# All steps of a group's scale in one slot, and the second pass and final scaling one slot sooner

## What was changed

P2 falls from 26 to 25 and P3 from 52 to 50, which also shifts the buffer counts and HEAD (22 to 21) derived from them. The steps of a scale, spread over two slots before, stand in one slot, at other places in the order of VectorE and TensorE. The first two tiles of the second pass issue `product1` twice.

```diff
--- before.py
+++ after.py
@@ -1402,8 +1402,8 @@
     x4_d, od, w1, w2, b2, BR = v["x4_d"], v["od"], v["w1"], v["w2"], v["b2"], v["BR"]
     K1 = CM + BR
     GN = QGROUPS * GT
-    P2 = GT + 5
-    P3 = P2 + 3 + GT + 2
+    P2 = GT + 4
+    P3 = P2 + 3 + GT + 1
     XR, YR, QR, FR, OR = 8, 3, P2 + 1, 6, P3 - P2 + 1
     HEAD = P2 - 4
     ONES = 3
@@ -1576,10 +1576,12 @@
                         elif step == 1:
                             dve.wait_ge(gam_row, i + 1)
                             reduce(gamma_top[:, k:k + 1], sm_ps[0:1, GROW:GROW + rows], axis=AX.X, op=ALU.max).then_inc(gam_top, 1)
-                        else:
+                        elif step == 2:
                             dve.wait_ge(gam_col, i + 1)
                             col = (scale1, scale2)[k][g % 2][:, 0:1]
                             ts(col, sm_ps[0:rows, GCOL:GCOL + 1], QEPS, None, ALU.add).then_inc(gam_s, 1)
+                        else:
+                            col = (scale1, scale2)[k][g % 2][:, 0:1]
                             dve.wait_ge(gam_s, 3 * i + 1)
                             nc.vector.reciprocal(col, col).then_inc(gam_s, 1)
                             dve.wait_ge(gam_s, 3 * i + 2)
@@ -1591,7 +1593,6 @@
                         wait(dve, s_o, n + 1)
                         reduce(top2[:, (n // GT) % 2, n % GT:n % GT + 1], o[:, n % OR, :], axis=AX.X, op=ALU.max,
                                apply_absolute_value=True).then_inc(s_top2, 1)
-                    largest(s - 1, 2)
                     n = s - 1
                     if has(n):
                         wait(dve, n_var, n + 1)
@@ -1614,17 +1615,19 @@
                         wait(dve, s_cut, n + 1)
                         dve.wait_ge(xf_in[n % FR], 16 * (n // FR + 1))
                         stt(o[:, n % OR, :], o[:, n % OR, :], -QCLIP, xf[:, n % FR, :], ALU.max, ALU.add).then_inc(s_fin, 1)
+                    largest(s, 1)
                     n = s - P2 - 1
                     if has(n):
                         wait(dve, s_hhi, n + 1)
                         wait(dve, s_out, n - 1)
                         stt(h_lo[n % 2][:, :, :], h[n % 2][:, 0:HB - 1, :], QCLIP, h_hi[n % 3][:, :, :], ALU.min, ALU.subtract).then_inc(s_hlo, 1)
+                    largest(s, 2)
                     n = s - 2
                     if has(n):
                         wait(dve, n_bc, n + 1)
                         wait(dve, s_ylo, n - YR + 1)
                         tt(y[n % YR][:, :], x4[:, n % XR, :], out_ps[0:CM, 0:T], ALU.mult).then_inc(n_y, 1)
-                    largest(s, 1)
+                    largest(s, 3)
 
             @block.tensor
             def _(pe):
@@ -1638,11 +1641,6 @@
                     return last
 
                 for s in SLOTS:
-                    for k, g, i in scaling(s - 1):
-                        rows = (128, C)[k]
-                        pe.wait_ge(gam_top, i + 1)
-                        mm(sm_ps[0:rows, GCOL:GCOL + 1], const("ones")[0:1, 0:rows], gamma_top[:, k:k + 1],
-                           start=True, stop=True).then_inc(gam_col, 1)
                     n = s - 1
                     if has(n):
                         wait(pe, n_sq, n + 1)
@@ -1670,10 +1668,22 @@
                         wait(pe, s_hcut, n + 1)
                         last = mm(out_ps[0:C, 0:T], v["w2_last"][:, :], h_cut[n % 2][:, :], start=False, stop=True)
                         last.then_inc(s_out, 1)
+                    for k, g, i in scaling(s):
+                        rows = (128, C)[k]
+                        pe.wait_ge(gam, i + 1)
+                        wait(pe, n_cp, s)
+                        turn(sm_ps[0:1, GROW:GROW + rows], gamma[0:rows, k:k + 1], ident[0:rows, 0:rows]).then_inc(gam_row, 1)
                     n = s - P2
                     if has(n):
                         wait(pe, s_h, n)
+                        if n < 2:
+                            product1(hid_ps, n)
                         product1(hid_ps, n).then_inc(s_hid, 1)
+                    for k, g, i in scaling(s):
+                        rows = (128, C)[k]
+                        pe.wait_ge(gam_top, i + 1)
+                        mm(sm_ps[0:rows, GCOL:GCOL + 1], const("ones")[0:1, 0:rows], gamma_top[:, k:k + 1],
+                           start=True, stop=True).then_inc(gam_col, 1)
                     n = s - 2
                     if has(n):
                         wait(pe, n_pw, n + 1)
@@ -1682,11 +1692,6 @@
                         for j in range(NCH):
                             last = turn(out_ps[0:CM, chunk(j)], root[n % 2][:, j:j + 1].to_broadcast([CH, CM]), ident[0:CH, 0:CH])
                         last.then_inc(n_bc, 1)
-                    for k, g, i in scaling(s):
-                        rows = (128, C)[k]
-                        pe.wait_ge(gam, i + 1)
-                        wait(pe, n_cp, s)
-                        turn(sm_ps[0:1, GROW:GROW + rows], gamma[0:rows, k:k + 1], ident[0:rows, 0:rows]).then_inc(gam_row, 1)
 
 
 _INS = ['x', 'L0_conv_dw_w0', 'L0_conv_dw_b0', 'L0_conv_dw_w1', 'L0_conv_dw_b1', 'L0_conv_ln1_g', 'L0_conv_ln1_b',
```

## The program it belongs to

```python
def _quantize_activations_groupwise(x):
    n = x.shape[0]
    gs = n // NUM_GROUPS
    xq = jnp.zeros_like(x)
    for g in range(NUM_GROUPS):
        ag = x[g * gs:(g + 1) * gs]
        gamma = jnp.max(jnp.abs(ag))
        xq = xq.at[g * gs:(g + 1) * gs].set(jnp.clip(ag * QB / (gamma + EPS), -QB + EPS, QB - EPS))
    return xq
def _bitlinear(x, W, b):
    Wb = _binarize_weights_groupwise(W)
    y = jnp.einsum('btc,oc->bto', x, Wb) + b
    return _quantize_activations_groupwise(y)
h = _bitlinear(x, W1, b1)
h = jax.nn.gelu(h, approximate=False)
out = _bitlinear(h, W2, b2)
...
t = t + _L1_ffn_ref(_ln_t(t), ...)
```

## Where the time went without the edit

| | us |
|---|---|
| median of three runs | 2394.25 |
| lowest, highest | 2378.2, 2399.98 |
| profiled execution, its own time | 2390.66 |
| its span | 2388.4 |
| PE busy in the span | 2105.2 (88%) |
| DVE busy | 1695.3 (71%) |
| ACT busy | 1315.4 (55%) |
| POOL busy | 1475.0 (62%) |

### Its profile

How to read it: one execution, slowest core, us unless ns; L and a number is a source line. 1 busy time by engine, 2 the same in 40 slices (tenths; PEclk the granted TensorE clock), 3 DMA queues, 4 the chain that set the end, 5 groups by cost and what they waited for, 6 DMA issues and landing times. The chain is left out here.

```text
span 2388.4 us, 38967 instructions
## 1 busy us (share of the span) xinstructions
PE 2105.2 (88%) x12006; PEld 1356.0 (57%) x12006; DVE 1695.3 (71%) x3131; ACT 1315.4 (55%) x1713; POOL 1475.0 (62%) x1195
## 2 busy tenths in 40 slices
PE   3275588999998999999999999999879999999984
PEld 2133355666665666666666666666546666666642
DVE  4675876777887767888765665654335678999988
ACT  0212244666564666665666666656412677776784
POOL 1354475767774777886665555544345678887942
PEclk9987599999998999999999999999969899999997
DMA  5555421133331223321111111111021112333335
GB/s 122 125 142 133 123 66 44 38 99 95 83 99 39 60 61 78 84 57 52 53 53 45 45 45 45 36 30 30 19 87 48 33 36 73 105 98 96 93 100 180
DMA packets 119523, 176.01 MB, mean 74 GB/s; under 512 B 25621, under 2 KB 118682, under 8 KB 118938
## 3 DMA queue, kind: packets, MB, share of 16 engines
q1 hardware_dynamic: 119322, 173.53, 26.7%
HBM read 116.24 MB, written 57.19 MB: 73 GB/s over the span
## 5 line engine op out<-in xcount | busy, mean ns | idle before, releaser
L1019 DVE SCALAR_TENSOR_TENSOR cv<-pad,taps,cv 128x448 f32<-128x448 f32 x392 | 305.8, 806 | 2.2
L1270 PE MATMUL hid_ps<-mid_y,up 98*128 98x448 f32 x672 | 288.2, 566 | 21.3 <-DVE mid_y L1062 19.1
L797 POOL TENSOR_TENSOR root<-var,consts 112x4 f32<-112x4 f32 x112 | 137.4, 1227 | 231.8 <-DVE var L1081 231.7
L1369 PE MATMUL yz_ps<-h,down 128*97 128x448 f32 x672 | 274.8, 545 | 0.0
L801 POOL TENSOR_TENSOR lo<-sq,hi 97x448 bf16<-97x448 f32 x112 | 115.8, 1034 | 170.1 <-ACT hi L879 170.1
L1160 PEld LDWEIGHTS x_ps<-consts,root 112*97 112x97 f32 x1344 | 168.8, 167 | 89.6 <-issue 64.9
L918 ACT ACTIVATE sq<-x 97x448 f32<-97x448 f32 x112 | 64.6, 577 | 266.6 <-DVE x L1127 266.6
L868 ACT ACTIVATE h<-hid_ps 128x1344 f32<-128x1344 f32 x112 | 144.7, 1292 | 116.6 <-PE hid_ps L1270 115.9
L1516 POOL TENSOR_SCALAR g_h_cut<-g_h 128x448 f32<-128x448 f32 x105 | 144.3, 1374 | 102.2 <-ACT g_h L1558 99.6
L1160 PE MATMUL x_ps<-consts,root 112*97 112x112 f32 x1344 | 194.5, 268 | 12.3 <-POOL root L815 8.0
L1526 POOL TENSOR_TENSOR g_root<-g_var,consts 112x4 f32<-112x4 f32 x105 | 192.0, 1828 | 3.6 <-DVE g_var L1599 3.6
(11 more groups left out here) (261 smaller groups left out, 5555.3 us busy)
## 6 DMA issues: line engine op xcount, KB each, us to landing
xb<-in_x SPq DMA_DIRECT2D x112, 168.0 KB, 3.5
xc<-conv_stream SPq DMA_DIRECT2D x112, 168.0 KB
xin<-in_x SPq DMA_DIRECT2D x112, 168.0 KB
ffn_stream<-x SPq DMA_DIRECT2D x105, 168.0 KB
g_x<-ffn_stream SPq DMA_DIRECT2D x105, 168.0 KB
g_xf<-ffn_stream SPq DMA_DIRECT2D x105, 168.0 KB, 2.7
out<-g_o SPq DMA_DIRECT2D x105, 168.0 KB, 2.5
sx<-in_x SPq DMA_DIRECT2D x252, 56.0 KB, 2.0
```

What stands on the lines that cost most here:

```text
L1019: ins = stt(o, src, taps[:, k, at_:at_ + 1], o, ALU.mult, ALU.add)
L1270: last = mm(hid_ps[:, m, 0:T], up[:, 128 * m:128 * m + 128], y2[0:CX, :], start=True, stop=True)
L1369: last = mm(y_ps[0:CM, 0:T], down[:, m, :], h[:, m, :], start=(m == 0), stop=(m == HB - 1))
```

## Timing with the edit

Faster: a run takes 1.0% less time than it did.

The changed kernel takes 2361.55 us (median of four runs, 2359.01 to 2366.35), the kernel before 2388.24 us (median of four, 2378.2 to 2399.98). The ratio is 0.9895 with a 95% interval of 0.9857 to 0.9934: 25 us, or 16 to 34 us, faster.

What follows compares the result with a forecast made beforehand. The prediction took TensorE and VectorE both as close to full in last-stage slots with first and second pass. It summed 2394.25 - 0.6 (slots and products) - 12 (scale steps), rounded to 2383 us, range 2366 to 2397.

Steps and rivals of the forecast that it cites:

- -12 us: Last stage, ten scale steps: 8 steps at 0.9 us of hidden waits plus 5 us of saved short clock drops.
- The long stretch of lower clock after it probably stays: Behind the first scale, which waits as before with no second pass beside it: the lower clock (0.82 in one window) remains.
- Returns 2.2 us: Last stage, doubled products: one fewer in the first pass, two more in the second, at 1.1 us each, cost 2.2 us.
- About -0.6 us: Last stage: 2.8 us gained by 156 slots instead of 158, less 2.2 us for the doubled products.
- The strongest way to the other side: After the first scale: gaps merge, some 20 us more at half clock, doubled products added, 2404 us; no separate chance given.

## Looking back

### Why the prediction was wrong

The forecast was 2383 us, 11 us faster, with a range from 2366 to 2397 us. The kernel took 2361.55 us against 2388.24 us: the direction was right, the forecast gain less than half of the measured one.

**The main cause of the gain** is that TensorE idles less at the scale steps (the chain from the largest values of a group to its scale) and runs less often at half clock behind them. The last stage, from the first normalized tile to the end of the span, became 21.7 us shorter (624.4 to 602.7 us; 624.5 to 602.4 us in a second pair of profiles). With the new order of the scale steps alone it took 612.0 us: 12.4 us. Starting the second pass one slot and the final scaling two slots sooner on top gave 6.0 us (606.0), of which 4.2 us are the two slots that are fewer at the end. Issuing W1's product twice for the first two tiles of the second pass gave another 3.3 us (602.7).

**"-12 us" for the ten scale steps: right in sum, with other parts.** I counted 8 steps at 0.9 us and 5 us of short clock drops. The order alone gave 12.4 us, nearly all of it at six steps, those that lie behind the first scale and in front of the last normalized tile; the three steps behind that tile gave 0.2 us together. Beyond the steady 4.91 us a slot, the stretch with these six steps took 18.0 us before (19.7 us in a second profile) and 6.0 us after. The three steps without a clock drop were 1.8 to 2.0 us over, so six would be about 11 us: some 5 us were shorter waits, where I had 7 us, and some 7 us the clock, where I had 5 us. That the two errors cancel is luck. In the kernel before the clock fell behind three of the six (one slot took 10.07 us). In all profiles with the old order it fell behind 18 of 36 such steps, in those with the new one behind none of 30. Each of these falls came behind idle time of TensorE, and each rise behind matmuls. The Trainium skill, in "TensorE: Matmul & The Clock Gate", Part 1, puts it as "the default state is throttled, and activity releases the throttle"; this trace agrees in the direction, as long stretches read 0.50 or 1.00 (1.2 or 2.4 GHz), but 25.6 us of matmuls went by at half clock before it rose.

**"The long stretch of lower clock after it probably stays": this step failed.** Behind the first scale, where no second pass runs beside the chain, the matmuls ran at half clock for 25.6 us before (22.6 us in a second profile), and for 5.5 us after (5.2 us). The idle time is as long as it was (1.86 us and 0.37 us, against 1.47, 0.45 and 0.34 us), and the clock still falls. But it comes back sooner. In all ten profiles in which it fell there, it came back in the first slot with three products (of W1 or W2, six matmuls each), and the change brings that slot forward: the earlier second pass by one slot, the doubled products to the slot right behind the gap. A slot with two products takes 6.56 us at half clock instead of 3.4 us. With one product of the kernel before issued three times right behind the gap, and nothing else changed, half clock lasted 4.8 us, and the five slots from the first scale on took 27.3 us instead of 33.7 us (32.1 us in the second profile of the kernel before). The times of the whole kernel didn't show this gain (2381.19 us against 2378.99 us, ratio 0.9975 to 1.0049). With the idle time of the changed kernel filled by two products the clock didn't fall at all, and the last stage took 599.8 us.

**"Returns 2.2 us": wrong in sign.** I priced the two doubled products as added work at full clock. The change without them is 3.3 us slower in the last stage (606.0 against 602.7 us); put alone into the kernel before they make it 3.4 us faster (621.0 against 624.4 us).

**"About -0.6 us" for slots and products together: mis-sized by some 9 us.** They gave 6.0 + 3.3 = 9.3 us. The slots at the end were counted rightly: behind the last normalized tile two slots fewer saved 4.4 us (3.3 and 1.2 us a slot). What was missing is the clock. In front of that tile the sum had 1.7 us of cost, two slots with three passes for one with one pass and one with two; the five slots from the first scale on became 1.8 us shorter instead (33.7 to 31.9 us), as half clock there lasted 18.7 instead of 25.6 us. The doubled products, 2.2 us of cost in the sum, took it down to 5.5 us.

**The rest can't be put down to the change.** The forecast started from a median of 2394.25 us of three runs; with a fourth it was 2388.24 us. Taken off the forecast's start, the 21.7 us of the last stage alone would give 2372.5 us, inside its range. The stages in front of the last one, where nothing was changed, ended at 1764.04 us in the profile of before and at 1755.07 us in that of after, but at 1754.37 and 1761.18 us in second profiles of the same two kernels. So they vary by as much as those 9 us without any edit; what makes them vary is not shown. The interval of the ratio, 16 to 34 us, holds the 22 us of the last stage.

**The strongest way to the other side**, a longer low clock behind the first scale and 2404 us, named the quantity that decided, but it went the other way.

### What to carry to other kernels

In a pipeline of slots a short chain across engines belongs in one slot, each of its steps behind work that doesn't need it: TensorE's wait of about 1 us stood at each of the six steps in the middle, and it cost up to 5 us in one slot, since the clock fell behind it. Where a gap of TensorE can't be hidden, look in the trace which slots lie between it and the return of the clock: price them at half clock, and price added matmuls right behind the gap as possible savings, not only as work. And when whole-kernel times spread by 1%, measure the stage that was changed, in parts and more than once: here it repeated to 0.3 us, but in the kernel before two parts of it differed by about 1.7 us each and cancelled.

### What was not expected of the hardware

TensorE stayed at half clock for 25.6 us while the windows show it busy all the time (10.00 of 10.00 us at PEclk 0.50). Behind the first scale the clock came back in the first slot with three products in all ten profiles in which it had fallen, and in none of the slots with two in front of it. Yet at the start of the last stage it came back at the end of a slot with two, in all eleven profiles; what makes the difference is open. And redundant matmuls made the stage faster: by 3.3 us for 12 more in the changed kernel, and by 4.8 to 6.5 us in the five slots behind the first scale for 6 more in the kernel before.
